# Attention and table-lookup FFN on 8 cores: early down products for batch 0, the norm as x * r + s, bias loads split and a new order of units

**Trace summary.** One profiled execution on the slowest core, in us unless ns is written; L12 is line 12 of the kernel. 1 busy time (PEld: TensorE's weight loads), 2 busy tenths in 40 slices (PEclk: granted clock), 3 DMA queues, 4 the chain that ended last, 5 costly groups with the idle time before them and its releaser, 6 DMA issues.

```text
span 180.0 us, 2687 instructions; the slowest of 8 cores (179.1 to 180.0 us)
## 1 busy us (share of the span) xinstructions
PE 146.0 (81%) x968; PEld 99.2 (55%) x968; DVE 143.7 (80%) x147; ACT 147.6 (82%) x186; POOL 140.6 (78%) x152
## 2 busy tenths in 40 slices
PE   0030999999997999897975679993899999999991
PEld 0030895545454664446444555692877677777750
DVE  4755555679967899999999879998576978979942
ACT  3257699899999999999966498983779999999920
POOL 6499587799999968868887339489696999899810
PEclk9999999999999999999999789999589999999999
DMA  4999995991015001500150000033000410100003
GB/s 98 233 177 291 265 276 184 302 126 30 4 16 102 0 4 10 106 0 4 11 109 0 0 4 0 4 38 78 0 0 0 66 26 0 16 0 0 0 0 102
DMA packets 5392, 12.07 MB, mean 67 GB/s; under 512 B 2627, under 2 KB 2883, under 8 KB 4868
## 3 DMA queue, kind: packets, MB, share of 16 engines
q0 software_dynamic: 1440, 4.26, 15.5%
q1 hardware_dynamic: 3940, 7.65, 14.1%
HBM read 15.25 MB, written 0.46 MB: 87 GB/s over the span
## 4 chain that ended last, share of the span: by engine, by line
ACT 31%; PE 28%; DVE 10%; DMA 9%; SPq 8%; issue 6%; POOL 6%; DVEq 0%; POOLq 0%; ACTq 0%
ACT ring L552 14%; PE bank_pair L517 14%; DMA res<-in_res 9%; PE bank_pair L533 8%; ACT mask_ps L559 7%; DVE expanded_to L732 6%; SPq L371 5%; ACT bank_pair L586 4%; ACT mask_ps L562 3%; PE bank_pair L399 3%; POOL delta L911 2%; PE bank_pair L454 2%; POOL expanded_to L886 1%; DVE prob L667 1%; DVE inv_den L752 1%
## 5 line engine op out<-in xcount | busy, mean ns | idle before, releaser
L886 POOL TENSOR_SCALAR ring<-ring,slope,height 128x1024 f32<-128x1024 f32 (+2 forms) x72 | 79.9, 1115 | 22.7 <-ACT ring L552 22.3
L732 DVE COPY_PREDICATED expanded_to<-mask_ps,ring 128x2048 f32<-128x2048 int32 (+2 forms) x36 | 81.5, 2265 | 18.5 <-POOL ring L886 11.4
L552 ACT ACTIVATE ring<-idx,corner 128x1024 f32<-128x1024 uint16 (+2 forms) x72 | 75.2, 1064 | 8.3 <-DMA idx<-in_idx 8.3
L399 PE MATMUL bank_pair<-expanded_to 128*128 128x375 f32 (+1 forms) x112 | 42.7, 532 | 0.0
L886 POOL TENSOR_SCALAR expanded_to<-idx,pair_step,pair_base 128x1024 f32<-128x1024 uint16 (+2 forms) x36 | 39.6, 1106 | 3.0 <-DMA idx<-in_idx 2.6
L559 ACT ACTIVATE mask_ps<-idx,minus 128x1024 int32<-128x1024 uint16 (+2 forms) x36 | 37.2, 1033 | 0.3 <-DVE expanded_to L732 0.2
L517 PEld LDWEIGHTS bank_pair<-hs_t,expanded_to 128*128 128x128 f32 (+1 forms) x176 | 29.9, 210 | 6.7 <-issue 5.5
L517 PE MATMUL bank_pair<-hs_t,expanded_to 128*128 128x112 f32 (+2 forms) x176 | 31.8, 340 | 1.3 <-ACT hs_t L596 0.8
L399 PEld LDWEIGHTS bank_pair<-expanded_to 128*128 128x128 f32 (+1 forms) x112 | 20.6, 189 | 18.5 <-issue 11.7
L745 DVE COPY_PREDICATED expanded_to<-mask_ps,expanded_to 128x1024 f32<-128x1024 int32 (+2 forms) x18 | 21.9, 1214 | 1.8 <-ACT mask_ps L562 1.2
L562 ACT ACTIVATE mask_ps<-idx,minus 128x1024 int32<-128x1024 uint16 (+2 forms) x18 | 18.6, 1033 | 2.5 <-DVE expanded_to L732 2.2
(11 more groups left out here) (88 smaller groups left out, 133.2 us busy)
## 6 DMA issues: line engine op xcount, KB each, us to landing
idx<-in_idx POOLq DMA_DIRECT2D x7, 512.0 KB, 5.2
expanded_to<-in_ctx SPq DMA_DIRECT2D x2, 750.0 KB, 21.9
expanded_to<-in_wq SPq DMA_DIRECT2D x1, 1024.0 KB, 10.9
expanded_to<-in_wk SPq DMA_DIRECT2D x1, 1024.0 KB, 15.1
expanded_to<-in_wv SPq DMA_DIRECT2D x1, 1024.0 KB, 22.3
wo<-in_wo SPq DMA_DIRECT2D x1, 1024.0 KB, 11.5
x<-in_x SPq DMA_DIRECT2D x1, 448.0 KB, 5.0
q_blk<-q_t SPq DMA_DIRECT2D x8, 56.0 KB, 5.4
```

Source lines behind the costliest of these rows:

```text
L399: mm = nc.tensor.matmul(to[0:rows, 0:cols], left(k), right(k), start=(k == 0), stop=(k == KT - 1))
L552: nc.scalar.activation(leaf_to(n, leaf), chunk_idx(n), ACT.Abs, bias=corner[:, COLUMN[leaf]:COLUMN[leaf] + 1]).then_inc(fold_done, 1)
L732: nc.vector.copy_predicated(both_halves(n), choice.unsqueeze(1).broadcast_to([P, 2, width(n)]), both_leaves(n, ("low_mid", "low_out")[leve ...
L886: nc.gpsimd.tensor_scalar(leaf_to(n, leaf), from_, times, plus, ALU.mult, ALU.add).then_inc(leaf_done, 1)
```

**Timings so far.**

| what | value |
|---|---|
| time, median of 3 runs | 182.37 us (182.2 to 182.38) |
| profiled execution: time, span | 182.81 us, 180.0 us |
| busy: PE / DVE / ACT / POOL | 146.0 / 143.7 / 147.6 / 140.6 us |
| chain that ended last: ACT / PE / DVE / DMA | 31% / 28% / 10% / 9% |
| POOL L886 idle before, for ACT ring | 22.3 us |
| ACT idle for DMA of indices (L552) | 8.3 us |
| ACT idle before L596, for PE transposes | 6.5 us, 2 times |

**Task.**

```python
def _L0_xattn_ref(hs, at, attention_mask, Wq, bq, Wk, bk, Wv, bv, Wo, bo, gamma, beta, rs):   # cut
    q, k, v = heads(hs @ Wq.T + bq), heads(at @ Wk.T + bk), heads(at @ Wv.T + bv)   # 16 heads of 32
    scores = clip(q @ k.T / sqrt(32)); probs = softmax(where(mask, scores, -1e4))
    delta = clip(rs, 0, 0.3) * ((probs @ v) @ Wo.T + bo)
    return layernorm(delta) * gamma + beta
def _L0_ffn_ref(x, lut, gate_idx, up_idx, down_idx):
    gate, up = x @ lut[gate_idx].T, x @ lut[up_idx].T      # 1376 x 512 indices each, 16-entry table
    return (silu(gate) * up) @ lut[down_idx].T
x = x + tanh(g_xattn) * _L0_xattn_ref(layernorm(x), ctx, mask, ...)   # x: 16 x 112 x 512, ctx: 16 x 375 x 512, fp32
x = x + tanh(g_ffn) * _L0_ffn_ref(layernorm(x), lut, gate_idx, up_idx, down_idx)
```

**Patch.**

- New `ORDER` and new slots. `xn0` moves behind `s14 s15 pv12` on TensorE and from slot 61 to slot 64 on ScalarE; the two copies of `hs` move from slot 4 to slot 1 on ScalarE, and the reciprocal root of the first norm from slot 3 to slot 1 on GpSimd; the steps of batch 0's second norm move from slots 58 to 60 to slots 55 to 60 there.
- New units `d0` to `d4`: the down products of FFN tiles 0 to 4 for batch 0, in bank 2, of which two stand before `xn1` and three behind it. `down(j)` then does batch 1 alone for these tiles.
- The second norm on GpSimd is x * r + s instead of (x - m) * r, with one more small instruction for s = -m * r.
- bq, bk and bv have semaphores of their own, bk and bv are loaded behind the first ctx, and unit `r` waits for bv alone.

The two dictionaries' many other slots, with all of `DVE_AT`, are left out or shown as they stand:

```diff
--- before.py
+++ after.py
@@ -61,36 +61,44 @@
 LAST = []
 DOUBLES = TT * NG // 2
 EARLY = 5
+DOWN = 2
+DOWNS = 5
 
 ORDER = (
-    "hs0 hs1 q0 q1 q2 q3 k00 k01 r k02 v00 v01 k03 v02 s00 k10 s01 k11 pv00 s02 k12 s03 pv01 k13 s04 v10 s05 v11 "
-    "v12 s10 pv02 pv03 s11 o0 pv10 s12 s13 pv11 xn0 s14 s15 pv12 pv13 f0 o1 f1 f2 f3 f4 xn1").split()
-
-ACT_AT = {"hs0": 4, "hs1": 4, "q0": 6, "q1": 9, "q2": 10, "q3": 11, "k00": 14, "k01": 15, "k02": 17, "k03": 27,
-    "tanh": 27, "s00": 30, "k10": 33, "s01": 33, "k11": 33, "s02": 36, "k12": 38, "s03": 38, "k13": 42,
-    "s04": 42, "s05": 46, "s10": 52, "s11": 56, "s12": 60, "s13": 61, "xn0": 61, "s14": 62, "s15": 62, "f0": 67,
-    "f1": 71, "f2": 72, "f3": 75, "f4": 75, "xn1": 75, "silu0": 76, "silu1": 78, "silu2": 82, "silu3": 85,
-    "silu4": 88, "silu5": 94, "silu6": 97, "silu7": 103, "silu8": 106, "silu9": 112, "silu10": 123}
...
-POOL_AT = {"root": 3, "consts": 18, "affine": 30, "beta0": 30, "beta1": 33, "ln00": 58, "ln01": 58, "ln02": 58,
-    "ln03": 60, "ln04": 60, "ln05": 60, "ln10": 67, "ln11": 67, "ln12": 67, "ln13": 69, "ln14": 69, "ln15": 69}
+    "hs0 hs1 q0 q1 q2 q3 k00 k01 r v00 k02 k03 v01 v02 s00 k10 s01 k11 s02 pv00 k12 s03 pv01 k13 s04 v10 s05 "
+    "pv02 v11 v12 pv03 s10 s11 o0 pv10 s12 s13 pv11 s14 s15 pv12 xn0 pv13 f0 o1 f1 f2 f3 f4 d0 d1 xn1 d2 d3 d4").split()
+
+ACT_AT = {"hs0": 1, "hs1": 1, "q0": 6, "q1": 7, "q2": 9, "q3": 10, "k00": 14, "k01": 14, "k02": 19, "k03": 22,
+    "tanh": 22, "s00": 28, "k10": 30, "s01": 30, "k11": 32, "s02": 32, "k12": 35, "s03": 35, "k13": 38,
+    "s04": 38, "s05": 43, "s10": 51, "s11": 53, "s12": 58, "s13": 58, "s14": 61, "s15": 61, "xn0": 64, "f0": 67,
+    "f1": 72, "f2": 72, "f3": 74, "f4": 75, "xn1": 76, "silu0": 79, "silu1": 81, "silu2": 84, "silu3": 87,
+    "silu4": 89, "silu5": 92, "silu6": 97, "silu7": 101, "silu8": 105, "silu9": 110, "silu10": 123}
...
+POOL_AT = {"root": 1, "consts": 24, "affine": 26, "beta0": 28, "beta1": 28, "ln00": 55, "ln01": 55, "ln02": 55,
+    "ln03": 58, "ln04": 58, "ln05": 60, "ln06": 60, "ln10": 67, "ln11": 67, "ln12": 67, "ln13": 69, "ln14": 69,
+    "ln15": 69, "ln16": 69}
 
 
 def _plan():
     last = [None] * BANKS
     age = [-1] * BANKS
+    free = list(range(BANKS))
 
     def unit(name):
-        if name.startswith("s"):
+        if name == "d0":
+            free.remove(DOWN)
+        if name.startswith("d"):
+            place = (DOWN,)
+        elif name.startswith("s"):
             place = min(((0, 1), (2, 3)), key=lambda pair: max(age[bank] for bank in pair))
         else:
-            place = (min(range(BANKS), key=lambda bank: age[bank]),)
+            place = (min(free, key=lambda bank: age[bank]),)
         names = [n for n, _ in UNITS]
         BEFORE[name] = sorted({last[bank] for bank in place if last[bank]}, key=names.index)
         UNITS.append((name, place[0]))
@@ -244,7 +252,9 @@
         w_loaded = {n: sem(f"{n}_loaded") for n in ("wq", "wk", "wv", "wo")}
         lut_loaded = sem("lut_loaded")
         consts_loaded = sem("consts_loaded")
-        biases_loaded = sem("biases_loaded")
+        bq_loaded = sem("bq_loaded")
+        bk_loaded = sem("bk_loaded")
+        bv_loaded = sem("bv_loaded")
         rows_loaded = sem("rows_loaded")
         idx_loaded = [sem(f"idx_loaded{i}") for i in range(SLOTS)]
         q_placed = sem("q_placed")
@@ -280,8 +290,8 @@
         hid_done = sem("hid_done")
         down_mm = sem("down_mm")
         y_done = sem("y_done")
-        CONSTS = 5
-        LN, LN_POOL = 6, 6
+        CONSTS = 4
+        LN, LN_POOL = 6, 7
 
         def first_of(j):
 
@@ -360,13 +370,14 @@
                 sp.dma_start(lut[:, 0:LUT], ins["lut"]).then_inc(lut_loaded, 16)
                 sp.dma_start(x[:], ins["x"].rearrange("(b s) h -> s b h", b=B)).then_inc(x_loaded, 16)
                 sp.dma_start(wq, ins["wq"]).then_inc(w_loaded["wq"], 16)
-                sp.dma_start(bq[:], ins["bq"]).then_inc(biases_loaded, 16)
-                sp.dma_start(bk[:], ins["bk"]).then_inc(biases_loaded, 16)
+                sp.dma_start(bq[:], ins["bq"]).then_inc(bq_loaded, 16)
                 sp.dma_start(wk, ins["wk"]).then_inc(w_loaded["wk"], 16)
                 sp.dma_start(ctx[0], ins["ctx"][0]).then_inc(ctx_loaded[0], 16)
+                sp.dma_start(bk[:], ins["bk"]).then_inc(bk_loaded, 16)
+                sp.dma_start(bv[:], ins["bv"]).then_inc(bv_loaded, 16)
                 sp.dma_start(wv, ins["wv"]).then_inc(w_loaded["wv"], 16)
                 sp.dma_start(ctx[1], ins["ctx"][1]).then_inc(ctx_loaded[1], 16)
-                for tile, name in ((bv[:], "bv"), (mask[:], "mask"), (gates[:, 0:1], "g_xattn"), (gates[:, 1:2], "g_ffn"),
+                for tile, name in ((mask[:], "mask"), (gates[:, 0:1], "g_xattn"), (gates[:, 1:2], "g_ffn"),
                                    (res[:, 0:1], "res")):
                     sp.dma_start(tile, ins[name]).then_inc(consts_loaded, 16)
                 for tile, name in ((gamma, "gamma"), (beta, "beta"), (bo, "bo")):
@@ -422,7 +433,7 @@
                             pe.wait_ge(w_loaded["wv"], 16)
                         project(name, lambda k: ctx[b][:, k, t * TP:(t + 1) * TP], lambda k: wv[:, k, :], TP, H)
                     elif kind == "r":
-                        pe.wait_ge(consts_loaded, 16 * CONSTS)
+                        pe.wait_ge(bv_loaded, 16)
                         to = begin(name)
                         for k in range(KT):
                             mm = nc.tensor.matmul(to[0:TP, k * P:(k + 1) * P], bv[:, k:k + 1].broadcast_to([P, TP]), ident[:],
@@ -496,6 +507,15 @@
                                 mm = nc.tensor.matmul(to[:, part * S:(part + 1) * S], weights[:, at:at + P], xf_t[:, k, 0, :],
                                                       start=(k == 0), stop=(k == KT - 1))
                         mm.then_inc(unit_mm, 1)
+                    elif kind == "d":
+                        j, = args
+                        at = TCOL[j] + 2 * KT * JW[j]
+                        expanded(pe, at + H)
+                        emptied(pe, f"f{j}")
+                        if j == 0:
+                            begin(name)
+                        nc.tensor.matmul(bank[DOWN][0:S, 0:H], early_hid[j], weights[:, at:at + H], start=(j == 0),
+                                         stop=False).then_inc(unit_mm, 1)
                     else:
                         b, = args
                         pe.wait_ge(ln_pool, LN_POOL * (b + 1))
@@ -526,13 +546,12 @@
                     pe.wait_ge(hid_done, j + 1)
                     if j == 0:
                         emptied(pe, f"f{EARLY - 1}")
-                        for part in (2, 3):
-                            emptied(pe, LAST[part])
-                    for b in range(B):
+                        emptied(pe, LAST[DOWN + 1])
+                    for b in range(1 if j < DOWNS else 0, B):
                         left = early_hid[j] if b < first_of(j) else hid[j % 2][0:w, b * S:(b + 1) * S]
                         mm = nc.tensor.matmul(bank[2 + b][0:S, 0:H], left,
                                               weights[0:w, at:at + H], start=(j == 0), stop=(j == JT - 1))
-                        mm.then_inc(down_mm, 1)
+                        mm.then_inc(down_mm, B if j < DOWNS else 1)
 
                 for name, _ in UNITS:
                     attention_unit(name)
@@ -569,12 +588,14 @@
                     done(act, name)
                     if kind == "k":
                         b, m = args
+                        if b == 0 and m == 0:
+                            act.wait_ge(bk_loaded, 16)
                         nc.scalar.activation(k_t[b][:, m, :], from_[:, 0:T], ACT.Identity, bias=bk[:, m:m + 1])\
                             .then_inc(freed_, 1)
                     elif kind == "q":
                         m, = args
                         if m == 0:
-                            act.wait_ge(biases_loaded, 16 * 2)
+                            act.wait_ge(bq_loaded, 16)
                         nc.scalar.activation(q_t[:, m, :, :].rearrange("p b s -> p (b s)"), from_[:, 0:ROWS], ACT.Identity,
                                              bias=bq[:, m:m + 1]).then_inc(freed_, 1)
                     elif kind == "s":
@@ -906,9 +927,13 @@
                         pool.wait_ge(ln_dve, LN * b + 6)
                         nc.gpsimd.tensor_scalar(rs[:, 3:4], mv_b[:, b, 1, 1:2], EPS_LN, 1.0, ALU.add, ALU.mult)\
                             .then_inc(ln_pool, 1)
+                    elif k == 5:
+                        pool.wait_ge(ln_pool, before + 5)
+                        nc.gpsimd.tensor_scalar(rs[:, 5:6], mv_b[:, b, 1, 0:1], rs[:, 4:5], -1.0, ALU.mult, ALU.mult)\
+                            .then_inc(ln_pool, 1)
                     else:
-                        pool.wait_ge(ln_pool, before + 5)
```

(18 more changed lines are left out.)

**Predicted.** TensorE's FFN tiles and the lookup just ahead bound the end, and the lookup decides. Stalls of 3.6 and 1.1 us or a little more give 4.7 to 5.5, less 1, about 4 us: 178.2 us, range 176.0 to 181.0.

**Outcome.** The kernel now needs 2.9% less time.

| | before | after |
|---|---|---|
| median | 182.38 us (182.2 to 182.39, 4 runs) | 177.08 us (177.01 to 177.17, 4 runs) |
| ratio | | 0.9713, 95% interval 0.9694 to 0.9732 |
| span of the profiled execution, slowest core | 180.0 us | 175.1 us |
| span of core 5 | 180.0 us | 174.2 us |
| span of core 1 | 179.2 us | 170.4 us |

A forecast was written before the change was run, and what follows sets the result against it.

The forecast's parts named there:

- The end is bound twice, so the early down products alone gain about 0.3 us: Final stretch: early down products take 4.3 us off TensorE, but alone gain about 0.3 us, as TensorE then waits for lookup.
- TensorE keeps pace by itself, and the lookup decides: At the end: TensorE gains as much from earlier xn1 and moved products, less 2.6 us; the lookup sets the time.
- The 3.6 us wait before the copy of xn0 goes: ScalarE's first stall for second-norm transposes: goes with xn0 three slots later and scores ahead of it, 3.6 us.
- the way to the other side: Stalls only move, to scores before xn0 and hs copies, costing their saving plus 1 or 2 us: 183.8 us; slower, chance 0.08.
- the 1 us taken off: Deduction from the lookup's gain: some freed time turns into new waits for scores or lookup pieces, 1 us.
- The shorter norm saves 1.1 us in each batch: Second norm on GpSimd: 2.09 us becomes about 0.76 plus an estimated 0.2 us, saving 1.1 us per batch.
- The second wait, 2.9 us before the copy of xn1, shrinks by 1.1 us or more: ScalarE's second stall for second-norm transposes, 2.9 us: shrinks by 1.1 us or a little more.
- The earlier start feeds TensorE, but gives ScalarE no less work: Start of the kernel: earlier rows feed TensorE but leave ScalarE's work the same; no gain was added for it.
- The first term: ScalarE's stall before the copy of xn0, expected to go: 3.6 us of the gain at the lookup's end.
- the second: ScalarE's stall before the copy of xn1, expected to shrink: 1.1 us or a little more at the lookup's end.

The follow-up runs named there:

- the new start alone: Kernel before plus three bias loads, v00 ahead of k02, and new slots of hs, q, k, r, v and first root: 186.06 us beside 188.8, ratio 0.9854.
- the second half alone: Kernel before plus the order from s14 on, norm as x * r + s, early down products and later slots: 184.83 us beside 188.8.

**Why the sum was nearly right and its terms were not.**

**The cause.** The change gives 5.3 us (182.38 to 177.08), because both of the engines' lines that meet at the end came forward: the last down products on TensorE end at 170.4 instead of 176.2 us, and the last chunk of the lookup at 167.3 instead of 173.0 us (core 5). The parts bring this about together. In the experiments, at a lower granted clock, the kernel before took 188.8 us. There the new start alone gave 1.5% (186.1 us), all of the second half alone 4.0 us (184.8 us), and the early down products alone 0.2% (188.4 us), since then the lookup's engines hold TensorE back. In company they are worth about 4 us: the changed kernel without them took 186.5 us, and with them, but with the old norm, 182.3 to 182.6; the median spans of cores 0 to 3, whose clock was the higher, were 181.2 and 177.4 us. The new place of xn0, the transposes of batch 0's second norm, is worth as much: in another group of runs cores 0 to 3 took 183.4 us in the kernel before, 178.9 in the changed kernel with the old norm, 183.9 in the changed kernel with xn0 ahead of the scores again, and 183.4 in that without the early products.

Step by step:

- *The end is bound twice, so the early down products alone gain about 0.3 us.* The number held: 188.4 us alone, beside 188.8. The wait was another: TensorE stood 3.0 us (core 3) not for the columns of the last tile but for hidden products of VectorE, which stand between the picks of the lookup.
- *TensorE keeps pace by itself, and the lookup decides.* Half right. TensorE's stretch from the transposes of xn1 to the end of the span fell from 55.0 to 52.2 us (core 5). Without the early products it took 55.4 to 59.3 us on cores 0 to 3 in the otherwise changed kernel, and with them (and the old norm) 53.6 to 53.9; the lookup's last chunk then came at 171.7 to 177.5 instead of 170.6 to 173.1 us, while ScalarE waited 3.5 instead of 2.1 us for gate products (core 3): a late TensorE makes the lookup late too. Part of their worth had not been foreseen. They fill TensorE's wait for xn1. From 122 to 134 us the granted clock was 0.72 to 0.86 on the cores of the kernel before, and 1.00 on all eight after; in the trace without the early products, on core 3 at 126 to 130 us, it stood at 0.50, the lower of the two levels (1.2 GHz), and 32 matmuls took 7.03 us, against 3.72 with the early products alone at 1.00. The Trainium skill (TensorE: Matmul & The Clock Gate, "HAM oscillation — how this bites in real kernels") describes such a loss in waits for loads, and advises to restructure the loop so that TensorE stays warm; these traces agree with 0.50 against 1.00. That the clock there makes the 4 us is not shown: with the early products alone it was full as well and the time moved by 0.2%, and without them core 0 held 1.00 from 126 to 130 us and ended later than core 3 (184.4 and 178.4 us).
- *The 3.6 us wait before the copy of xn0 goes.* It went, to nothing on core 5, but the stretch did not get shorter. ScalarE waited 5.6 us for scores instead (0.7 before), and from the first output projection to the second TensorE took 27.0 us instead of 23.8. This is the step that failed most: such a wait was named only as the way to the other side, and as one part of the 1 us taken off. Much of it goes with the clock. On core 5 the first output projection ran at a granted clock of 0.64 and took 6.01 us; on core 1 of the same execution, at 1.00, it took 3.69 us, ScalarE waited 1.9 us for scores, the stretch took 24.8 us, and the core ended at 170.4 us instead of 174.2. The move itself pays: in one group of runs the changed kernel with xn0 back ahead of the scores took 30.1 to 34.1 us for that stretch, and the changed kernel with the old norm 24.1 to 29.0; on the cores at full clock or near it there (0.98 and 1.00) it was 30.1 against 24.1 to 25.1 us.
- *The shorter norm saves 1.1 us in each batch.* The instructions have the forecast size (0.77 and 0.26 us for 2.09), but what the time has of it is not settled: with the old norm back the gain was 6.3 us by the times and 4.5 us by the spans of cores 0 to 3, and that of the whole change, in its own runs, 5.3. The wait for it is partly behind s14 and s15 in one batch and behind d0 and d1 in the other, and TensorE waited 1.04 us before xn1.
- *The second wait, 2.9 us before the copy of xn1, shrinks by 1.1 us or more.* It went altogether on core 5, and 2.1 us of waits for gate products went with it.
- *The earlier start feeds TensorE, but gives ScalarE no less work.* True and beside the point: it gave ScalarE less waiting. The copies of hs now stand in the wait for the second load of indices (waits for indices 8.3 to 6.2 us on core 5), and the first output projection begins 5.2 us earlier. Counted as nothing, the start was worth 1.5% alone.

So the forecast of about 4 us was a sum of 3.6 and 1.1 us or a little more, less 1; it leads to 178.4 us, and 178.2 was named. That it came near is in part luck. The first term is hidden in the ledger by the new wait for the scores, the part of the second that is the norm's instructions is not seen for certain, and the start, counted as nothing, and the early products, counted as keeping pace, stood in their place. What stays open: the changed kernel itself was not run beside these experiments, so whether the shorter norm costs or gives a little there is not known; and why core 1 alone kept its clock at the first output projection is not shown.

That one wait stops all that stands behind it on ScalarE is what makes such terms hard to add. The Trainium skill (TensorE: Matmul & The Clock Gate, "Architectural detail: the array is 16× 32×32, not 1× 128×128") calls the queues of ScalarE and VectorE strict FIFO. The trace agrees: during the 3.45 us before the scores came no fold of the lookup ran on ScalarE.

**What to carry to other kernels.**

Where two engines' lines meet at the end, price a change on each of them, and test the parts together as well as one by one: a part worth 0.2% alone was worth about 4 us in company. When a wait is taken out of an engine that works in order, look for the next input that it will wait for before the wait is booked as a gain. And where the clock falls in TensorE's wait just ahead of a dense stretch, work that fills the wait can shorten the stretch behind it too (32 matmuls in 3.72 instead of 7.03 us): read the granted clock of that stretch, and then whether the end waits for it, as the time moved by 0.2% when nothing else was changed.

**What the hardware showed unexpectedly.**

The granted clock differed between cores that run the same program at the same time, and their ends with it: seven cores of the changed kernel ended at 173.4 to 175.1 us, core 1 at 170.4 us, and the mean clocks were 0.946 to 0.968 and 0.990. On core 5 TensorE had been busy without a gap from 60 to 75 us and then stood 2.11 us for VectorE at 80 us, and the clock was 0.87 from 78 to 82 us and 0.64 from 82 to 90 us; core 1 stood as long (2.13 us) and held 1.00 in both. On core 5 an earlier TensorE gained 5.2 us up to that point and lost 3.2 us right behind it, and core 1 took 2.2 us less for that stretch. With the start alone, the second half alone and the early products alone all eight cores held 1.00 from 82 to 90 us.

Without the early down products every core fell below full clock between 122 and 134 us, in the kernel before, with the start alone, and in the changed kernel without them (0.69 to 0.97); in the changed kernel, with the second half alone and with the early products alone it was 1.00 on all eight. With the old norm, which has the early products too, it was 0.86 to 1.00.
